# New engine orders with other dense batches, and 21 extra products on TensorE around the first stage

### Which function is being tuned?

```python
h = silu(conv1d(xt, w_compress)); h = silu(conv1d(h, w_main, padding=1)); h = conv1d(h, w_expand)   # a1, a2, a3
y = layer_norm(h + x)                                                                               # l1
y = layer_norm(gelu(y @ w_ff1.T) @ w_ff2.T + y)                                                     # a4 to a6, l2
h = max over 3 neighbours in time                                                                   # a7
xn = layernorm(h); q = xn @ Wq; k = xn @ Wk                                                         # l3, b1, bq, bk
h = h + softmax(q @ k.T * scale) @ xn                                                               # sc, pt, at
xf = layernorm(h); gate = softmax(relu(xf @ gw1) @ gw2); the two largest, softmax of them           # l4, h1, g1, g2
for e in range(8):
    out += combine[:, e] * (gelu(xf @ we1[e] + be1[e]) @ we2[e] + be2[e])
out = h + out
```

### What was edited?

The sparse batches are 2, 3, 4, 5 instead of 0, 1, 4, 5, so the dense ones are 0, 1, 6, 7. All five lists are written anew. Seven products of the 128 x 128 identity with itself are put ahead of TensorE's waits for the first weights, and 14 behind the first a1; they write a PSUM bank (`IDLE_BANK`) whose first own use comes last of the eight, and nothing reads them. In the order before, the last `L2` of TensorE has D1.0 to D1.37 and D2.0 to D2.15 ahead of it; in the new one D1.0 to D1.31 and D2.0 to D2.14. The diff, with the lists cut to their beginning and to the stretch of the blocks:

```diff
-GROUPS = ((0, 1, 4, 5),)
+GROUPS = ((2, 3, 4, 5),)
...
 PE_ORDER = """
-a1.0:0 a2.0:0 a3.0:0 a1.1:1 a3.1:2 a1.2:2 a2.1:0 bf.0:2 a4.0:1 a2.2:3 a4.1:0 a3.2:1 a1.3:2 a3.3:3 a5.0:0 a6.0:0
...
-b1.7:3 pt0.6:4 pt1.6:2 pt2.6:5 bq.7:4 at.6:5 T.0:4 bk.7:2 L1.0:4 T.1:3 D2.12:7 L2.0:3 L1.1:2 T.2:3 T.3:7 sc0.7:4
-sc1.7:5 L2.1:2 h1.6:7 L1.2:3 T.4:7 L1.3:2 L2.2:3 L1.4:7 L2.3:3 sc2.7:2 L2.4:3 T.5:7 T.6:1 D2.13:0 L1.5:1 T.7:2
-pt0.7:5 pt1.7:0 L1.6:3 pt2.7:0 D1.30:5 T.8:2 D1.31:0 D2.14:7 L2.5:3 L2.6:5 L1.7:3 T.9:5 L1.8:0 L2.7:3 T.10:5
-L1.9:7 L2.8:5 T.11:3 L2.9:7 L1.10:3 L1.11:7 at.7:5 L2.10:7 L2.11:3 T.12:0 T.13:2 D1.32:1 L1.12:5 L1.13:1 T.14:3
-L2.12:5 L2.13:1 h1.7:5 L1.14:3 g1.3:5 T.15:1 D1.33:7 L2.14:1 g2.3:5 L1.15:1 T.16:7 D1.34:5 D2.15:3 L2.15:5
-T.17:7 L1.16:1 D1.35:7 D1.36:3 T.18:2 D1.37:0 L1.17:4 L2.16:2 L1.18:7 L2.17:4 ct.2:3 L2.18:7 ct.3:0 bd.2:3
...
+a1.0:0 a2.0:0 a1.1:1 a3.0:0 a3.1:1 a2.1:2 bf.0:1 a4.0:0 a1.2:3 a1.3:2 a4.1:0 a3.2:1 a3.3:3 a5.0:0 a2.2:2 a6.0:3
...
+pt1.7:5 pt2.7:4 at.6:1 at.7:4 T.0:7 D1.31:3 L1.0:7 T.1:3 D2.14:1 L2.0:3 L1.1:7 h1.6:3 T.2:1 T.3:4 h1.7:0 L2.1:7
+L1.2:4 T.4:7 L1.3:0 T.5:3 g1.3:4 L2.2:7 L1.4:4 T.6:7 L2.3:3 L1.5:4 T.7:3 L2.4:7 L2.5:4 L1.6:7 L1.7:3 T.8:4 T.9:0
+L2.6:7 L2.7:3 L1.8:7 T.10:3 L1.9:0 T.11:4 L2.8:7 L2.9:0 L1.10:7 T.12:0 L1.11:4 T.13:3 L2.10:7 L1.12:4 T.14:7
+L2.11:3 L1.13:4 T.15:3 L2.12:7 L1.14:4 T.16:7 L2.13:3 L1.15:4 T.17:3 L2.14:7 L1.16:4 T.18:7 L2.15:3 L2.16:4
+L1.17:3 L1.18:4 g2.3:7 L2.17:3 L2.18:4 D2.15:3 D1.32:4 D1.33:7 D1.34:0 D1.35:1 D1.36:5 D1.37:4 ct.2:7 ct.3:0
...
 POOL_ORDER = """
-xb.0 xb.1 xb.2 xb.3 p1.0 xb.4 p1.1 xb.5 xb.6 xb.7 p1.2 p1.3 p2.0 p2.1 p1.4 p1.5 p2.2 p3.0 p3.1 p2.3 p2.4 p2.5
-p4.0 p3.2 p4.1 p3.3 p1.6 p1.7 p4.2 p3.4 p4.3 p3.5 scat.0 scat.1 scat.2 scat.3 scat.4 scat.5 scat.6 scat.7 scat.8
-scat.9 scat.10 p4.4 scat.11 p2.6 p4.5 p2.7 p3.6 scat.12 scat.13 scat.14 scat.15 scat.16 scat.17 scat.18 scat.19
-scat.20 scat.21 scat.22 scat.23 p3.7 lw.0 lw.1 lw.2 lw.3 lw.4 lw.5 p4.6 lw.6 lw.7 lw.8 lw.9 lw.10 lw.11 lw.12
-lw.13 lw.14 lw.15 p4.7 lw.16 lw.17 lw.18 gat.0 gat.1 gat.2 gat.3 gat.4 gat.5 gat.6 gat.7 gat.8 gat.9 gat.10
+xb.0 xb.1 xb.2 xb.3 p1.0 p1.1 xb.4 xb.5 xb.6 xb.7 p1.2 p1.3 p2.0 p2.1 p1.4 p1.5 p3.0 p3.1 p2.2 p2.3 p1.6 p1.7
+p2.4 p2.5 p4.0 p3.2 p4.1 p2.6 p2.7 p3.3 p4.2 p3.4 p4.3 p3.5 p4.4 scat.0 scat.1 scat.2 scat.3 p4.5 scat.4 scat.5
+scat.6 scat.7 scat.8 scat.9 scat.10 scat.11 p3.6 p3.7 scat.12 scat.13 scat.14 scat.15 scat.16 scat.17 scat.18
+scat.19 scat.20 scat.21 scat.22 scat.23 lw.0 lw.1 lw.2 lw.3 p4.6 p4.7 lw.4 lw.5 lw.6 lw.7 lw.8 lw.9 lw.10 lw.11
+lw.12 lw.13 lw.14 lw.15 lw.16 lw.17 lw.18 gat.0 gat.1 gat.2 gat.3 gat.4 gat.5 gat.6 gat.7 gat.8 gat.9 gat.10
...
+
+WARM = (7, 14)
 BANK = {tuple(word.split(":")[0].split(".")): int(word.split(":")[1]) for word in PE_ORDER.split()}
+IDLE_BANK = list(dict.fromkeys(BANK.values()))[-1]
...
+            def keep_busy(times):
+
+                for _ in range(times):
+                    pe.matmul(PS[IDLE_BANK][:, 0:128], ident[:], ident[:], start=True, stop=True)
+
             pe.wait_ge(S["ident"], 4)
+            keep_busy(WARM[0])
             pe.wait_ge(S["pad"], 9)
             pe.wait_ge(S["wc"], 16)
             for name, n in pieces(PE_ORDER):
...
                     last.then_inc(S["a1"], 1)
+                    if n == 0:
+                        keep_busy(WARM[1])
```

More of the change, by code:

```diff
@@ L66 @@
-rk.2:2 cnt.0:3 b1.6:7 D1.16:1 bq.6:7 bk.6:1 D1.17:2 D1.18:1 D1.19:2 D1.20:1 D1.21:2 sc0.6:7 sc1.6:2 sc2.6:4
-hr.7:1 bd.1:6 D2.8:3 D1.22:1 D1.23:7 D2.9:2 D2.10:4 D1.24:5 D1.25:7 D1.26:3 D1.27:5 D2.11:2 D1.28:4 D1.29:5
-b1.7:3 pt0.6:4 pt1.6:2 pt2.6:5 bq.7:4 at.6:5 T.0:4 bk.7:2 L1.0:4 T.1:3 D2.12:7 L2.0:3 L1.1:2 T.2:3 T.3:7 sc0.7:4
-sc1.7:5 L2.1:2 h1.6:7 L1.2:3 T.4:7 L1.3:2 L2.2:3 L1.4:7 L2.3:3 sc2.7:2 L2.4:3 T.5:7 T.6:1 D2.13:0 L1.5:1 T.7:2
-pt0.7:5 pt1.7:0 L1.6:3 pt2.7:0 D1.30:5 T.8:2 D1.31:0 D2.14:7 L2.5:3 L2.6:5 L1.7:3 T.9:5 L1.8:0 L2.7:3 T.10:5
@@ L71 @@
-L1.9:7 L2.8:5 T.11:3 L2.9:7 L1.10:3 L1.11:7 at.7:5 L2.10:7 L2.11:3 T.12:0 T.13:2 D1.32:1 L1.12:5 L1.13:1 T.14:3
-L2.12:5 L2.13:1 h1.7:5 L1.14:3 g1.3:5 T.15:1 D1.33:7 L2.14:1 g2.3:5 L1.15:1 T.16:7 D1.34:5 D2.15:3 L2.15:5
-T.17:7 L1.16:1 D1.35:7 D1.36:3 T.18:2 D1.37:0 L1.17:4 L2.16:2 L1.18:7 L2.17:4 ct.2:3 L2.18:7 ct.3:0 bd.2:3
-D2.16:7 D2.17:3 D1.38:0 D1.39:7 D2.18:4 D1.40:7 D1.41:0 D2.19:3 D2.20:0 D1.42:7 D1.43:3 D1.44:4 D1.45:7 D2.21:3
-D1.46:7 D1.47:4 D1.48:0 D2.22:7 D2.23:3 bd.3:0 D1.49:7 D1.50:4 D1.51:0 D1.52:7 D2.24:4 D2.25:7 D1.53:0 D1.54:4
@@ L76 @@
-D1.55:3 D2.26:0 D1.56:3 D1.57:4 D1.58:7 D1.59:3 D2.27:4 D2.28:3 D2.29:7 D1.60:4 D1.61:3 D1.62:0 D1.63:4 D2.30:3
-D2.31:4
+a1.0:0 a2.0:0 a1.1:1 a3.0:0 a3.1:1 a2.1:2 bf.0:1 a4.0:0 a1.2:3 a1.3:2 a4.1:0 a3.2:1 a3.3:3 a5.0:0 a2.2:2 a6.0:3
+a6.1:2 a4.2:0 a3.4:1 a3.5:4 a4.3:5 a2.3:6 a7.0:3 a7.1:2 a5.1:0 a4.4:2 hr.0:0 hr.1:2 a6.2:6 a6.3:2 a4.5:0 a3.6:3
+a3.7:5 a5.2:0 b1.0:4 bq.0:4 bk.0:3 b1.1:0 a7.2:6 a6.4:1 sc0.0:3 sc1.0:6 sc2.0:2 bq.1:5 bk.1:0 a7.3:4 a6.5:7
+sc0.1:4 sc1.1:0 sc2.1:6 pt0.0:2 pt1.0:1 pt2.0:3 a4.6:4 a4.7:2 at.0:1 pt0.1:4 pt1.1:6 pt2.1:2 a5.3:0 hr.2:6
@@ new lines @@
+at.1:2 hr.3:7 a7.4:6 a7.5:1 a6.6:0 h1.0:4 a6.7:6 b1.2:2 D1.0:4 D1.1:7 D1.2:1 h1.1:3 bq.2:2 bk.2:4 g1.0:7 D1.3:2
+sc0.2:4 sc1.2:7 b1.3:2 sc2.2:1 g2.0:0 bq.3:2 bk.3:3 a7.6:0 D1.4:2 sc0.3:3 sc1.3:0 pt0.2:1 pt1.2:7 pt2.2:4
+sc2.3:5 D1.5:7 at.2:4 pt0.3:5 hr.4:6 pt1.3:0 pt2.3:3 ct.0:5 ct.1:1 a7.7:0 at.3:3 bd.0:1 bd.1:0 h1.2:6 hr.5:5
+D2.0:4 b1.4:5 D2.1:2 bq.4:5 h1.3:7 bk.4:3 D1.6:5 g1.1:1 sc0.4:3 sc1.4:4 b1.5:2 g2.1:1 sc2.4:5 bq.5:2 bk.5:3
+D1.7:4 pt0.4:5 sc0.5:3 sc1.5:2 sc2.5:5 pt1.4:1 pt2.4:0 D2.2:7 at.4:1 rk.1:3 hr.6:7 D2.3:2 pt0.5:5 pt1.5:0
@@ new lines @@
+pt2.5:1 D1.8:4 D1.9:3 at.5:7 h1.4:4 hr.7:3 D2.4:2 D1.10:4 D1.11:7 D1.12:3 D1.13:4 D1.14:7 D1.15:3 h1.5:4 D2.5:7
+g1.2:4 D1.16:3 D1.17:7 g2.2:4 D2.6:3 D1.18:4 D2.7:7 D2.8:3 D1.19:4 D1.20:2 D1.21:1 D1.22:4 rk.2:2 cnt.0:1
+D1.23:0 D2.9:4 b1.6:0 D2.10:2 bq.6:0 b1.7:3 bk.6:7 D1.24:0 D1.25:2 bq.7:3 bk.7:0 D1.26:2 D1.27:3 D2.11:4 D2.12:3
+D2.13:1 sc0.6:0 sc1.6:3 sc2.6:1 sc0.7:7 sc1.7:4 sc2.7:2 D1.28:0 D1.29:3 pt0.6:1 D1.30:7 pt1.6:4 pt2.6:1 pt0.7:2
+pt1.7:5 pt2.7:4 at.6:1 at.7:4 T.0:7 D1.31:3 L1.0:7 T.1:3 D2.14:1 L2.0:3 L1.1:7 h1.6:3 T.2:1 T.3:4 h1.7:0 L2.1:7
@@ new lines @@
+L1.2:4 T.4:7 L1.3:0 T.5:3 g1.3:4 L2.2:7 L1.4:4 T.6:7 L2.3:3 L1.5:4 T.7:3 L2.4:7 L2.5:4 L1.6:7 L1.7:3 T.8:4 T.9:0
+L2.6:7 L2.7:3 L1.8:7 T.10:3 L1.9:0 T.11:4 L2.8:7 L2.9:0 L1.10:7 T.12:0 L1.11:4 T.13:3 L2.10:7 L1.12:4 T.14:7
+L2.11:3 L1.13:4 T.15:3 L2.12:7 L1.14:4 T.16:7 L2.13:3 L1.15:4 T.17:3 L2.14:7 L1.16:4 T.18:7 L2.15:3 L2.16:4
+L1.17:3 L1.18:4 g2.3:7 L2.17:3 L2.18:4 D2.15:3 D1.32:4 D1.33:7 D1.34:0 D1.35:1 D1.36:5 D1.37:4 ct.2:7 ct.3:0
+bd.2:7 D2.16:5 bd.3:7 D2.17:0 D2.18:7 D1.38:0 D1.39:5 D1.40:7 D1.41:0 D1.42:5 D1.43:7 D2.19:0 D1.44:7 D2.20:5
@@ L78 @@
+D2.21:7 D1.45:5 D1.46:0 D1.47:7 D1.48:5 D1.49:0 D2.22:7 D1.50:0 D1.51:5 D2.23:4 D2.24:5 D2.25:4 D1.52:5 D1.53:7
+D1.54:4 D1.55:5 D1.56:7 D1.57:4 D2.26:5 D2.27:4 D2.28:5 D1.58:4 D1.59:7 D1.60:5 D1.61:4 D1.62:7 D1.63:5 D2.29:4
+D2.30:5 D2.31:7
 """
 DVE_ORDER = """
-a1.0 a2.0 a3.0 a3.1 a1.1 a1.2 bf.0 a4.0 a2.1 a3.2 a3.3 a2.2 a6.0 a6.1 a3.4 a3.5 a7.0 a7.1 mp.0 a1.3 a6.2 hr.0
-hr.1 l2.2 be1.0 a6.3 a7.2 a6.4 bq.0 bq.1 bk.1 sc0.0 sc1.0 sc2.0 a7.3 mp.1 sc0.1 sc1.1 sc2.1 a6.5 a2.3 at.0 pt2.1
-a7.5 hr.2 at.1 l4.0 hr.3 bq.2 mp.2 sc0.2 sc1.2 sc2.2 a3.6 a3.7 pt1.2 pt0.2 sc0.3 sc1.3 sc2.3 at.2 pt1.3 g2.0
@@ L83 @@
[L83 to L87, removed]
@@ L88 @@
-da.27 da.28 da.29 fin.3 da.30 da.31
+a1.0 a2.0 a1.1 a3.0 a3.1 l1.0 bf.0 l1.1 a2.1 a1.2 a3.2 a3.3 a1.3 a2.2 a6.0 a6.1 a3.4 a3.5 a4.2 a4.3 l1.4 mp.0
+l1.5 a2.3 hr.0 hr.1 a6.2 a6.3 a3.6 l3.1 a3.7 bk.0 be1.0 a6.4 sc0.0 sc1.0 sc2.0 bq.1 l1.7 bk.1 mp.1 sc0.1 sc1.1
+pt0.0 pt2.0 sc2.1 a6.5 a4.6 a4.7 at.0 l2.5 hr.2 at.1 a6.6 h1.0 a6.7 mp.2 hr.3 l3.3 sc0.2 sc1.2 b1.3 sc2.2 g2.0
+bq.3 bk.3 g3.0 cw.0 sc0.3 sc1.3 sc2.3 l2.7 at.2 hr.4 at.3 l3.4 mp.3 hr.5 h1.2 bd.0 bk.4 da.0 da.1 sc0.4 sc1.4
+b1.5 bd.1 g2.1 sc2.4 bq.5 g3.1 sc0.5 sc1.5 sc2.5 da.2 at.4 rk.1 da.3 l4.4 hr.6 at.5 da.4 hr.7 l4.5 h1.5 da.5
@@ L89 @@
+g2.2 da.6 g3.2 da.7 rk.2 l3.6 l3.7 b1.6 da.8 da.9 da.10 b1.7 cnt.0 da.11 bk.6 da.12 da.13 sc0.6 sc1.6 sc2.6
+sc0.7 sc1.7 sc2.7 pt0.7 pt1.7 at.6 at.7 da.14 yv.0 l4.7 yv.1 yv.2 yv.3 yv.4 yv.5 yv.6 yv.7 yv.8 yv.9 yv.10 yv.11
+yv.12 yv.13 yv.14 yv.15 yv.16 g2.3 yv.17 yv.18 g3.3 cw.3 da.15 bd.2 da.16 bd.3 da.17 da.18 fin.0 da.19 da.20
+da.21 fin.1 da.22 da.23 da.24 da.25 fin.2 da.26 da.27 da.28 fin.3 da.29 da.30 da.31
 """
 ACT_ORDER = """
-a1.0 a2.0 a1.1 l1.0 a1.2 l1.1 a2.1 a2.2 a4.1 a1.3 a5.0 l1.2 l1.3 a4.2 l2.0 l2.1 a4.3 l1.4 a5.1 a4.4 l1.5 hr.0
@@ L92 @@
[L92 to L101, removed]
@@ L102 @@
-dg.49 dg.50 dg.51 dg.52 dg.53 dg.54 dg.55 dg.56 dg.57 dg.58 dg.59 dg.60 dg.61 dg.62 dg.63
+a1.0 a2.0 a1.1 a2.1 a4.0 a1.2 a4.1 a1.3 a5.0 a2.2 l1.2 l1.3 l2.0 l2.1 a7.0 a7.1 a2.3 a4.4 a5.1 hr.0 hr.1 a4.5
+l3.0 a5.2 b1.0 l2.2 bq.0 b1.1 a7.2 l2.3 l1.6 sc0.0 a7.3 l2.4 sc1.0 sc2.0 sc0.1 pt1.0 sc1.1 sc2.1 pt0.1 pt1.1
```

(18 more changed lines are left out.)

### What did one profiled run look like?

The page is one execution under the profiler, slowest core; times in us unless marked ns, Lnnn a source line. Parts: engine busy times, 40 slices in busy tenths (PEclk is TensorE's granted clock), DMA queues, the critical chain, the costliest instruction groups (busy, mean ns, idle before and its releaser), DMA issues.

```text
span 287.7 us, 5162 instructions
## 1 busy us (share of the span) xinstructions
PE 248.6 (86%) x1484; PEld 191.6 (67%) x1484; DVE 156.2 (54%) x646; ACT 160.7 (56%) x333; POOL 130.7 (45%) x225
## 2 busy tenths in 40 slices
PE   2458797999699989949999979999999999996990
PEld 0234485768548658839783857788897888774880
DVE  1044647878888868843678833413242444354451
ACT  1126657696498877725756754587436672442330
POOL 8738344712533515785017763320222005787730
PEclk9986977999999999995999999999999999999898
DMA  5659997000000000110001127764556021132211
GB/s 123 186 162 271 326 405 295 0 0 2 1 2 0 2 2 21 45 36 10 0 2 30 48 63 260 245 208 160 186 190 232 26 75 39 45 80 68 66 49 53
DMA packets 22318, 28.87 MB, mean 100 GB/s; under 512 B 5791, under 2 KB 18532, under 8 KB 22292
## 3 DMA queue, kind: packets, MB, share of 16 engines
q1 hardware_dynamic: 16132, 19.02, 20.4%
q0 software_dynamic: 5584, 9.44, 10.5%
q10 hardware_dynamic: 576, 0.10, 0.2%
HBM read 10.28 MB, written 11.98 MB: 77 GB/s over the span
## 4 chain that ended last, share of the span: by engine, by line
PE 43%; POOL 22%; issue 15%; DVE 7%; DMA 5%; ACT 3%; POOLq 2%; ACTq 1%; DVEq 0%
POOL xs L469 10%; POOL yg L491 9%; PE PS L1143 6%; PE PS L1134 5%; PE PS L970 4%; PE PS L1117 4%; PE PS L1055 3%; PE PS L1037 3%; DMA wm_p<-in_wm 3%; PE PS L1110 3%; PE PS L949 2%; POOL rstd L446 2%; PE PS L1006 2%; PE PS L1007 2%; PE PS L986 2%
## 5 line engine op out<-in xcount | busy, mean ns | idle before, releaser
L621 ACT ACTIVATE gd<-PS,bias 128x373 f32<-128x373 f32 x64 | 35.6, 573 | 29.7 <-PE PS L1110 28.4
L1117 PEld LDWEIGHTS PS<-w_all,gd 128*125 128x125 f32 x384 | 48.5, 201 | 3.8 <-issue 0.6
L1117 PE MATMUL PS<-w_all,gd 128*125 128x128 f32 x384 | 49.4, 286 | 0.0
L1110 PE MATMUL PS<-xt_sb,w_all 128*128 128x373 f32 x128 | 47.0, 488 | 2.7 <-DVE x_sb L871 2.4
L491 POOL DMA_INDIRECT yg<-ys,pos_y x24 | 29.2, 1217 | 25.7 <-issue 25.7
L469 POOL DMA_INDIRECT xs<-xn,pos_x x24 | 28.8, 1199 | 18.6 <-DVE pos_x L844 12.0
L871 DVE SCALAR_TENSOR_TENSOR x_sb<-PS,comb,x_sb 125x128 f32<-125x128 f32 x84 | 24.2, 344 | 20.8 <-PE PS L1117 20.0
L444 POOL TENSOR_TENSOR ve<-mv,eps 125x3 f32<-125x3 f32 x32 | 7.6, 238 | 57.7 <-DVE mv L654 57.6
L1110 PEld LDWEIGHTS PS<-xt_sb,w_all 128*128 128x128 f32 x128 | 21.8, 190 | 14.4 <-issue 6.0
L446 POOL TENSOR_TENSOR rstd<-ve,mhalf 125x3 f32<-125x3 f32 x32 | 27.5, 860 | 2.5
L479 POOL DMA_DIRECT2D blk_w<-w_all x19 | 10.5, 552 | 32.6 <-issue 23.1
(11 more groups left out here) (181 smaller groups left out, 452.2 us busy)
## 6 DMA issues: line engine op xcount, KB each, us to landing
xs<-gd SPq DMA_DIRECT2D x1, 6272.0 KB, 19.2
blk_w<-w_all POOLq DMA_DIRECT2D x19, 321.0 KB, 3.1
blk_x<-xs SPq DMA_DIRECT2D x19, 128.0 KB, 2.4
ys<-yblk SPq DMA_DIRECT2D x19, 128.0 KB, 2.0
xt_sb<-in_xt SPq DMA_DIRECT2D x8, 187.5 KB, 5.1
x_sb<-in_x SPq DMA_DIRECT2D x8, 187.5 KB
out<-ob SPq DMA_DIRECT2D x8, 186.0 KB
w_all<-in_we SPq DMA_DIRECT2D x1, 1024.0 KB
```

The lines of the kernel that those rows point to most:

```text
L621: act.activation(gd[:, k % GD, c, 0:TP], of("D1", n)[:, 0:TP], ACT.Gelu, bias=bias128[:, 2 + k % E * HC + c:3 + k % E * HC + c]).then_inc( ...
L1110: pe.matmul(f[:, 0:TP], w_all[:, k % E, c * 128:(c + 1) * 128], x32[:, DENSE[k // E], 0:TP], start=True, stop=True).then_inc(S["D1"], 1)
L1117: last = pe.matmul(f[0:P, j * D:(j + 1) * D], gd[:, n % GD, c, OFF[j]:OFF[j] + P], w_all[:, n % E, H + c * D:H + (c + 1) * D], start=(c == ...
```

### How long did it take before?

| | before |
|---|---|
| time, median of 3 runs | 287.95 us |
| time of the profiled execution | 289.53 us |
| its span, first to last instruction | 287.7 us |
| TensorE busy (matmul) | 248.6 us, 86% |
| ScalarE busy | 160.7 us, 56% |
| VectorE busy | 156.2 us, 54% |
| GpSimd busy | 130.7 us, 45% |
| chain that ended last: TensorE, GpSimd, issue | 43%, 22%, 15% |

### What did the forecast say?

The prediction took TensorE to bound the kernel from the blocks on. Its terms, 1 + 2 + 1.4 + 1 = 5.4 us, came off 287.95 us to give 282.6 us, range 277.5 to 287.5.

### Faster or slower?

New time over old: 0.9166, so faster.

The changed kernel took 264.67 us (median of 4 runs, 263.13 to 265.14), the kernel before 288.39 us beside it (4 runs): the ratio is 0.9166 with an interval of 0.9108 to 0.9224. The forecast of 282.6 us had the direction; the gain of 23.7 us is over four times the 5.4 us forecast, and 264.67 us is far outside the range of 277.5 to 287.5. Medians here are over all runs of a kernel, while the ratios leave out executions more than 1.5% above the fastest of the same kernel.

A forecast was written before the change was run, and what follows sets the result against it.

The forecast's parts named there:

- moving six D1 and one D2 behind the last block: End phase: gathers start 5 us earlier, TensorE's tail grows by the same 5.2 us; at most 2.38 us gained, 1 counted.
- The 1 us that was counted for a wait inside the tail: End phase: gain of 1 us counted, out of the 2.38 us for which TensorE waited inside its tail.
- the stretch between the first stage and the blocks: Between first stage and blocks: idle time that the new order closes, 1 us allowed as an estimate.
- 2 us and 1.4 us: First and second a2: products fill idle time before the first, saving 2 us; kept-up clock shortens the second by 1.4 us.
- the largest item of the sum, 3.4 us: The identity products' share at the first two a2: 2 us for the first and 1.4 us for the second.
- The 1.4 us for the second a2: Second a2, 3.52 us at granted clock 0.50: about 1.4 us less on the path if the products keep the clock up.
- The prediction's other side: Blocks: little work left to fill waits, 0.5 us lost per block, 9.5 us over 19; about 292 us; slower given 0.10.

### Why was the prediction right in its direction and wrong in its size?

**The main cause.** The new orders take idle time out of TensorE, and with it the stretches of low clock that came behind the idle time. With the new orders and none of the 21 products the kernel took 264.68 us, against 264.67 with them and about 288.4 before; in its profile TensorE idles 25.6 us instead of 39.1, and the same 1484 instructions take 237.8 us instead of 248.6: 13.5 + 10.8 = 24.3 us, all of the difference of the two spans (287.7 and 263.4). Of the 10.8 us, 9.3 are the clock by an estimate from the granted clocks of three stretches of each profile. How much the clock can do by itself was measured in the old orders: with 89 products of the identity in the idle places, put there to fill the waits and not to shorten them, that kernel took 280.61 us, a ratio of 0.9767. That the new orders carry the gain is shown; which of their many moved pieces carry it is shown for two pieces only.

**Right: TensorE and the end of the kernel.** The prediction said that moving six D1 and one D2 behind the last block only shifts work, since TensorE's tail grows by what the gathers gain. The tail did grow: from the last L2 to TensorE's last product it is now 49 us (208.9 to 257.9) against 44 (236.3 to 280.3), and TensorE sets the end with the gathers clear of it. The last block ends 27.4 us earlier, the longer tail gives 5.0 of them back, and the cause of the rest lies ahead of it. The 1 us that was counted for a wait inside the tail did not come: TensorE idles 2.8 us there now and did 2.4 before. But 2.0 us came behind its last product, where 7.4 us were left before and 5.4 are now.

**Wrong: the stretch between the first stage and the blocks was given 1 us, as an allowance.** This is the step that failed most: the term of 1 us stands against about 9. From 60 to 160 us TensorE's idle time fell from 8.5 us to 2.4 with the new orders alone, and its clock, down to 0.74 from 130 to 140 us before, stayed at 1.00, worth 3.0 us by the clocks of that stretch. TensorE had 198 of its 1484 instructions behind it at 60 us and 744 at 160 us before, and 237 and 852 with the new orders.

The chain of waits held a sign that was not followed: from 109.95 to 126.2 us it is eleven scatters on GpSimd, and then a small statistic (p4.4, one over the root of the variances for batch 4) that had stood in GpSimd's list behind them, while its input had been there since about 120.4 us. TensorE then waited 3.83 us. The new list puts the statistic ahead of the first scatter and its neighbour p4.5 behind the fourth. With these two put back behind the scatters in the new orders the kernel took 280.46 us, a ratio of 0.9678 to before instead of 0.9166, with one wait of 15.5 us. So the new orders need this place; how much of the 24 us it gave, against the 3.83 us wait of the old orders, this run doesn't say. Moved forward only as far as behind the seventh scatter, in the old orders, the statistic brought no gain: that kernel took 291.59 us, with GpSimd now waiting 2.46 us for its input and new waits on TensorE. The new lists as a whole have the input there at 113.95 us, ahead of the first scatter at 115.34. In no run did a better place pay without the other lists.

**Wrong: the clock was priced at the first two a2 only**, with 2 us and 1.4 us. By the durations the old kernel is at the low clock in its first a2, and by the granted clock in five more places: at 18 to 27, 36 to 40, 45 to 50, 127 to 136 and 264 to 270 us, each behind idle time of TensorE. The page "TensorE: Matmul & The Clock Gate" of the Trainium skill says (Part 1: The HAM clock gate) that the slow level is the default and that activity releases it, and that the levels are 1.2 and 2.4 GHz; the trace agrees, with 4.09 us for the first a2 behind idle time and 2.13 us behind the products. The wait of 3.83 us at 129 us cost at least 2.6 us again behind it, an estimate from the granted clocks of 0.50 and 0.62 from 130 to 133 and 133 to 136 us, with TensorE busy throughout.

**Wrong: the products were the largest item of the sum, 3.4 us, and show no gain here.** They did to the first a2 what was forecast (4.05 to 2.13 us). But the next product waits for its input, which lands at 14.85 us: without them it starts at 14.96. The 1.4 us for the second a2, by a clock that the products keep up, failed too: it took 3.51 us before, 2.58 with the new orders and the products, and 2.06 with the new orders alone, so its gain came from the orders. By the idle time and the clock the first 60 us gave about 6.6 us, with no product at all. In the old orders the products do pay, 285.38 us against 288.46 (0.9901): the total price was about right for the kernel that the prediction looked at and wrong for the one that it was about.

**Feared, and it did not come: blocks without filling work.** The prediction's other side had 0.5 us lost in each of the 19 blocks. From 160 to 200 us TensorE is busy for 40.00 of 40 us in the changed kernel; each block's transpose and first product fill the waits of the one before.

**The choice of batches** brings nothing by itself: with batches 0, 1, 6 and 7 dense in the old orders the kernel took 298.39 us, 4% slower. With the first six dense products of the new orders moved from 71 to 85 us to behind a7.7, at 89 to 95 us, it took 265.16 us. Whether the new orders would be as good with the old choice wasn't tried. With the new orders and no products, 5.5 us of idle time went from 160 us on: 2.3 ahead of the last L2, 1.2 in the tail and 2.0 behind TensorE's last product; to which moved pieces these belong, and the higher clock of the first 60 us, is open. Only the statistics were isolated.
